# The variances of four layer normalisations: eight passes of 128x128 weights a chunk, or 32 passes of 128x32

## The edit

The product of a 128-token tile of squares is cut into four products, each with 32 columns of weights, which write the four groups of 32 partitions of the same output column. The outputs have the same place and value. Nothing else in the kernel changes.

```diff
                     for t in range(TC):
-                        done = nc.tensor.matmul(bank[2 + (c - 1) % 2][:, t:t + 1], ln_sq[:, (c - 1) % 2, t * P:(t + 1) * P],
-                                                mean_col[:, :], start=True, stop=True)
+                        for g in range(0, P, 32):
+                            done = nc.tensor.matmul(bank[2 + (c - 1) % 2][g:g + 32, t:t + 1], ln_sq[:, (c - 1) % 2, t * P + g:t * P + g + 32],
+                                                    mean_col[:, :], start=True, stop=True)
                     done.then_inc(var_ready, 1)
```

## The computation

```python
def _layernorm(x, axis=-1, eps=1e-05):
    m = jnp.mean(x, axis=axis, keepdims=True)
    v = jnp.var(x, axis=axis, keepdims=True)
    return (x - m) / jnp.sqrt(v + eps)
...
    h = _L0_tok_ref(x, L0_tok_emb_weight, L0_tok_conv_weight)
    h = h + _L0_attn_ref(_layernorm(h, axis=-1), ...)
    h = h + _L0_ffn_ref(_layernorm(h, axis=-1), ...)
    h = h + _L1_attn_ref(_layernorm(h, axis=-1), ...)
    h = h + _L1_ffn_ref(_layernorm(h, axis=-1), ...)
    return h
```

## Baseline

| what | value |
|---|---|
| median of three runs | 1814.26 us (1809.67 to 1818.24) |
| the profiled execution | 1812.71 us, span 1810.8 us |
| PE busy | 1660.2 us, 92% of the span |
| PE weight loads busy | 891.3 us, 49% |
| VectorE busy | 949.0 us, 52% |
| ScalarE busy | 821.3 us, 45% |
| the chain that ended last | PE 79%, VectorE 8%, POOL 4%, ScalarE 3%, DMA 2% |
| the product of the variances (L490) | 256 passes in 128 products, median 250 ns a record |

### Its profile

The page is one execution under the profiler, slowest core; times in us unless marked ns, Lnnn a source line. Parts: engine busy times, 40 slices in busy tenths (PEclk is TensorE's granted clock), DMA queues, the critical chain, the costliest instruction groups (busy, mean ns, idle before and its releaser), DMA issues.

```text
span 1810.8 us, 28129 instructions
## 1 busy us (share of the span) xinstructions
PE 1660.2 (92%) x9260; PEld 891.3 (49%) x9261; DVE 949.0 (52%) x2016; ACT 821.3 (45%) x1726; POOL 232.5 (13%) x409
## 2 busy tenths in 40 slices
PE   6697879999699994799999999999879999999999
PEld 4655746565388882523333333333354444444443
DVE  6524477625144443597877778774233433434433
ACT  4243333334255541506666666667623334343343
POOL 0000000000750606521111111111100000000000
PEclk9899999999899995959999999999979999999999
DMA  6000000041132311331010000002022222113200
GB/s 219 2 2 1 7 1 1 1 167 55 60 93 60 103 55 47 111 107 36 19 33 23 32 24 29 26 2 94 1 58 39 52 53 52 18 34 52 53 6 6
DMA packets 67246, 83.03 MB, mean 46 GB/s; under 512 B 9517, under 2 KB 51762, under 8 KB 65978
## 3 DMA queue, kind: packets, MB, share of 16 engines
q1 hardware_dynamic: 63042, 73.22, 13.9%
q0 software_dynamic: 4096, 8.40, 1.6%
HBM read 58.19 MB, written 23.20 MB: 45 GB/s over the span
## 4 chain that ended last, share of the span: by engine, by line
PE 79%; DVE 8%; POOL 4%; issue 3%; ACT 3%; DMA 2%; SPq 0%; DVEq 0%; ACTq 0%; POOLq 0%
PE high L1515 9%; PE low L1587 9%; PE low L1596 6%; PE high L1596 6%; PE low L1480 6%; PE low L1413 5%; PE high L1422 5%; PE high L1496 4%; DVE arena_c L930 3%; PE high L1587 3%; PE high L1328 2%; PE high L1523 2%; PE low L1496 2%; POOL arena_c L1165 2%; POOL xbuf L1158 2%
## 5 line engine op out<-in xcount | busy, mean ns | idle before, releaser
L930 DVE TENSOR_REDUCE arena_c<-low 128x1 f32<-128x512 f32 (+3 forms) x640 | 348.0, 600 | 88.7 <-PE low L1480 69.2
L972 DVE TENSOR_TENSOR arena_b<-arena_b,arena_a 128x512 f32<-128x512 f32 x256 | 176.9, 692 | 279.1 <-ACT arena_b L1137 268.0
L1125 ACT ACTIVATE arena_c<-high 128x512 f32<-128x512 f32 (+3 forms) x426 | 211.8, 541 | 76.7 <-PE high L1496 76.4
L1480 PE MATMUL low<-arena_a 96*128 96x512 bf16 (+3 forms) x640 | 234.6, 377 | 9.9 <-DMA arena_a<-qk_parts 6.7
L1137 ACT ACTIVATE arena_b<-low,arena_b 128x512 f32<-128x512 f32 x192 | 131.7, 687 | 208.1 <-PE low L1587 208.1
L1587 PE MATMUL low<-xnT,arena_a 128*128 128x512 f32 x384 | 196.8, 595 | 0.8 <-DVE arena_c L964 0.8
L1515 PE MATMUL high<-arena_c,arena_b 128*32 128x512 f32 (+3 forms) x1280 | 189.7, 540 | 3.9 <-DVE arena_c L897 3.9
L1125 ACT ACTIVATE arena_c<-low 128x512 f32<-128x512 f32 x214 | 115.8, 541 | 86.4 <-PE low L1496 86.4
L1496 PE MATMUL high<-arena_a 99*128 99x512 bf16 (+3 forms) x426 | 146.6, 350 | 5.2 <-ACT arena_c L1125 5.2
L1480 PEld LDWEIGHTS low<-arena_a 96*128 96x128 bf16 x640 | 63.3, 99 | 162.2 <-DVE arena_c L930 116.1
L1087 ACT ACTIVATE arena_b<-low,arena_b 128x128 f32<-128x128 f32 x320 | 91.5, 368 | 111.4 <-PE low L1413 111.4
(11 more groups left out here) (267 smaller groups left out, 2283.7 us busy)
## 6 DMA issues: line engine op xcount, KB each, us to landing
arena_a<-leaf_rows SPq DMA_DIRECT2D x8, 2048.0 KB, 14.8
arena_a<-in_w SPq DMA_DIRECT2D x4, 2048.0 KB, 17.2
qk_parts<-arena_b SPq DMA_DIRECT2D x16, 384.0 KB, 3.4
arena_a<-qk_parts SPq DMA_DIRECT2D x32, 192.0 KB
xbuf<-arena_b SPq DMA_DIRECT2D x2, 2560.0 KB, 21.6
arena_b<-xbuf SPq DMA_DIRECT2D x80, 64.0 KB, 1.8
ybuf<-arena_b SPq DMA_DIRECT2D x80, 64.0 KB
arena_a<-qk_parts SPq DMA_DIRECT2D x32, 128.0 KB
```

Of the source, the lines that this page charges most:

```text
L930: nc.vector.tensor_reduce(pm[:, v % 2, qt, s:s + 1], bank[n % SB][:, 0:w], X, ALU.max).then_inc(s1_read, 1)
L972: nc.vector.tensor_tensor(h, h, pbc[:, c % 2, k // KF, :], ALU.mult).then_inc(weighed, 1)
L1125: nc.scalar.activation(PT[n % WR][:, q0:CH], bank[SB + n % SB][:, q0:CH], ACT.Exp).then_inc(exp_done, 1)
L1480: last = nc.tensor.matmul(out[:, 0:w], QS[0:KS_ROWS, u % RING, qt * P:(qt + 1) * P], KS[0:KS_ROWS, u % RING, CH * s:CH * s + w], start=Tru ...
```

## Timing with the edit

The changed kernel takes 1805.18 us (median of 12 runs, 1803.63 to 1812.26), the kernel before 1813.27 us beside it (12 runs, 1808.56 to 1818.24).

The account below looks back on a forecast made before the run. TensorE was taken to bound the variance stretches; 0.13 us for passes plus 0.15 us for leaving the tiled shape, over 28 chunks, added 8 us, for 1822 us, 8 times in 10 between 1811 and 1840.

Parts of the forecast that it names:

- TensorE ends last: In the variance stretches of the normalisations: TensorE holds the chain of waits, with 0.79 us for each chunk's eight passes.
- The count: Variance stretches on TensorE's chain: 28 of 32, as ScalarE and VectorE hold some in the first normalisation.
- 32 passes of 32 columns: Each chunk's variances: 32 passes at 27 to 31 ns take 0.86 to 0.99 us, 0.07 to 0.20 more than eight.
- The 27 ns: Variance passes: least price of a 32-column pass, taken as a quarter of 107 ns.
- the price follows the columns of the weights: Variance passes moving one column: little but a weight load, priced by weight columns, whose number the change leaves alone.
- The records of the loads: Weight loads: 204 ns for 128 columns, 108 ns for 32; four short ones no cheaper than a long one.
- The 31 ns: Variance passes: upper price of a pass, from back-to-back passes with 64*64 weights, 2.97/96.
- Leaving the tiled shape: Full-width work behind each chunk's variances: 0.19 us switching cost, part of which may hide, taken as 0.15 us.
- The strongest way to the other side: Variance passes to different column groups overlap: 20 ns each, 0.64 us for 32, 1810 us; faster by over 0.5% 0.03.
- The bad case: Variance passes at 65 ns each, as in L1328: 2.08 us a chunk, 36 us in all, 1850 us.
- The sum: Each chunk's variances and the work behind: 0.13 + 0.15 = 0.28 us more, times 28: 8 us.

## Review

### Why the prediction was wrong

The main cause of the 8 us is that consecutive products in different column groups (32 columns of weights each, which write 32 output partitions) run side by side on TensorE. The passes that form the variances of one chunk (a block) took 0.36 us in the changed kernel, where before they took 0.79. With the 32 passes kept and only their order changed, so that eight in a row go to the same group, the block goes from 0.36 to 0.80 us and the kernel from 1805.2 to 1817.1 us; with two groups in turn the block is 0.51 us. A smaller part, 2.9 us in one trace and 1.7 us in another, comes from TensorE's clock: with shorter blocks, more of the work behind them is done before the clock falls from 2.4 to 1.2 GHz (the half clock).

- TensorE ends last, and the block stands on the chain of waits, in 28 of the 32 chunks: right for the second and fourth normalisation, in which the change alone gives 1805.34 us, all of the gain. The count was too high: the chain of the kernel before holds 22 blocks, 14 of them in these two, and two at the start of the second normalisation are off it, as are three of the third. The first and third normalisation added nothing net.
- 32 passes of 32 columns at 27 to 31 ns each take 0.86 to 0.99 us, more than the eight: **this step failed.** They took 11 ns each, 0.36 us. The 27 ns was called a lower bound, as a quarter of 107 ns for a pass of 128 columns. No row stands beside the 107: the eight passes of a block took 0.79 us, 99 ns each, a quarter of which is 25 ns. That the price follows the columns of the weights holds for passes that follow one another in one group, which took those 25 ns, and not for passes to four. The records of the loads, 204 ns for 128 columns and 108 ns for 32, were read as a sign that four short loads are no cheaper than a long one; in the changed kernel such records of 113 ns lie over one another, one pass every 11 ns. The 31 ns came from passes with 64x64 weights, which alternate between two opposite quarters of the array; that is near the price of two in turn (16 passes of 128x64 took 35 ns each), and no measure for four. The rows to read were those of the kernel's own attention (L1515), shown below.

Eight passes in the attention of the kernel before, each with 128x32 weights and 512 moving columns, in its chain of waits:

```profile
1266.23 1.00 PE high L1515 x8
```

and the instructions of that microsecond by form (busy us, mean ns | idle before):

```profile
L1515 PE MATMUL high<-arena_c,arena_b 128*32 128x512 f32 x8 | 1.1, 605 | 0.0
```

Two passes of full width and 512 columns take 0.86 us, so eight in sequence would be 3.4 us; they took 1.00. The products go to the four column groups in turn, and these rows showed what that gives before the change was made. The other steps:

- Leaving the tiled shape costs 0.15 us a chunk: right in kind, and too high: the transposes behind took 0.58 us in place of 0.49, so 0.09 us. The Trainium skill, page "TensorEngine Tiling (Array Packing)", section Key Properties, says that a change of the tiling mode drains TensorE. This trace has a cost of 0.09 us behind the tiled passes, which agrees; it doesn't show whether that is a drain.
- The strongest way to the other side is that passes to different groups overlap, at 20 ns a pass, for 1810 us: the mechanism was named and given almost no weight, with a chance of 0.03 for faster by over 0.5%. It was sized at nearly twice the 11 ns. The same section of the Trainium skill says that different tiles can load weights and multiply in parallel. This case's runs agree, with a factor of 2.2 for four groups (0.80 to 0.36 us), not 4.
- The bad case, 65 ns a pass and 1850 us, came from 20 passes with 64-column weights (L1328) that took 1.30 us. Of those 20, 16 move 144 or 160 columns each, so they were no measure for passes that move one; 64-column passes that move one took 35 ns.
- The sum was 0.28 us more a chunk, and the chip gave 0.34 less. Over 28 chunks that would be 9.5 us. The measured 8.1 us is near to it by luck: the 14 blocks of the second and fourth normalisation on the chain give 4.8 us, and in the traces before and after 2.9 us more come from the half clock, which falls at a later point of the work (a row of 40 passes in the fourth, L1570, took 5.93 us before and 4.43 after; 16 passes behind the second, L1363, 3.24 and 1.86).
- Not forecast at all: the granted clock of TensorE as a term. It can outweigh the passes. With the 32 passes alternating between two groups in the third normalisation alone, a block is shorter there (0.51 for 0.79 us at the full clock) and the kernel takes 1820.97 us for 1812.72, with the half clock held until after 740 us in place of 722. With the same order in the second and fourth it takes 1809.82 us. What lets the clock rise in one of these kernels and not in the other stays open. The later fall of the clock is in the trace of every kernel with 0.36 or 0.51 us a block in the second and fourth normalisation, but its size varies: with the change in these two alone it gave 1.7 us in place of 2.9.

### What to carry to other kernels

A product that moves few columns is priced by the columns of its weights: eight passes with 128-column weights took 0.79 us moving one column (L490) and 0.80 us moving 16 (L1363). Cut into four 32-column products whose outputs lie in the four groups of 32 partitions, with the group as the innermost loop, the product of one column took less than half the time (0.36 for 0.79 us); the same cut with the group as the outer loop gained nothing (0.80 us). Before pricing a tiled pass, look for one with the same tiling and the same rotation in the kernel's own chain, and divide the chain's time by the passes. And where a stretch is reached at the half clock, measure a shorter block in that place by itself: with the passes by pairs in the third normalisation alone it cost 8 us here.

### What the runs showed of the hardware

- Passes of 128x32 float32 weights and one moving column: 25 ns each in one column group, 16 ns with products alternating between two groups, 11 ns between four. Two groups of 64 columns: 35 ns; one of 128: 99 ns.
- A record of such a load stays at 113 ns while passes follow at 11 ns.
- Four full-width transposes took 0.58 us behind tiled passes and 0.49 us behind full-width ones.
- With the passes by pairs in the third normalisation alone, the granted clock stayed at 1.2 GHz from 724 to 740 us with TensorE busy 8.00 of 8.00 us twice; in the kernel before it was at 2.4 GHz there. The kernel before itself took from 1810.28 to 1821.85 us in 39 executions, with a granted clock from 0.955 down to 0.946.
